# A SchNet-style message kernel: every filter product with the weights stationary over 512 edges, and the edge sum moved from TensorE to GpSimd factors and a VectorE accumulation

**Profiler page.** The page is one execution under the profiler, slowest core; times in us unless marked ns, Lnnn a source line. Parts: engine busy times, 40 slices in busy tenths (PEclk is TensorE's granted clock), DMA queues, the critical chain, the costliest instruction groups (busy, mean ns, idle before and its releaser), DMA issues.

```text
span 3495.5 us, 105411 instructions
## 1 busy us (share of the span) xinstructions
PE 3472.2 (99%) x37522; PEld 3050.4 (87%) x37522; DVE 3090.5 (88%) x5920; ACT 3178.2 (91%) x3209; POOL 1539.8 (44%) x1487
## 2 busy tenths in 40 slices
PE   8999999999999999999999999999999999999999
PEld 6888888888888888888888888888888888888887
DVE  7888888888888888888888888888888888888888
ACT  8999999999999999999999999999999999999998
POOL 4444444444444444444444444444444444444443
PEclk9999999999999999999999999999999999999999
DMA  5333333343333333333333333333333333333331
GB/s 132 76 75 89 87 76 76 78 91 82 75 81 83 87 76 75 89 85 77 76 77 91 83 75 79 83 89 76 75 89 84 79 76 76 89 86 75 77 84 42
DMA packets 69372, 283.99 MB, mean 81 GB/s; under 512 B 11376, under 2 KB 36208, under 8 KB 36336
## 3 DMA queue, kind: packets, MB, share of 16 engines
q1 hardware_dynamic: 69360, 283.85, 35.8%
HBM read 279.61 MB, written 4.19 MB: 81 GB/s over the span
## 4 chain that ended last, share of the span: by engine, by line
PE 99%; DVE 0%; DMA 0%; issue 0%; SPq 0%; POOL 0%; DVEq 0%; ACT 0%
PE filt_ps L601 53%; PE z_ps L589 27%; PE y_ps L621 15%; PE slot_ps L642 1%; PE slot_ps L631 1%; PE slot_ps L638 1%; PE y_ps L612 1%; PE slot_ps L628 0%; PE slot_ps L635 0%; DMA weights_sb<-weights 0%; DVE parts L400 0%; POOL parts L270 0%; DVE xn L327 0%; SPq L205 0%; DVE parts L406 0%
## 5 line engine op out<-in xcount | busy, mean ns | idle before, releaser
L270 POOL TENSOR_TENSOR parts<-gauss,parts 64x512 fp32r<-64x512 f32 x1027 | 1330.3, 1295 | 1724.3 <-DVE parts L400 1724.3
L601 PEld LDWEIGHTS filt_ps<-weights_sb,h 128*128 128x128 f32 x16384 | 1954.9, 192 | 85.6 <-issue 40.7
L601 PE MATMUL filt_ps<-weights_sb,h 128*128 128x128 f32 x16384 | 2014.4, 276 | 1.4 <-DVE rf L336 0.7
L518 ACT ACTIVATE soft<-z_ps,weights_sb 128x1024 f32<-128x1024 f32 x1025 | 1140.2, 1112 | 285.0 <-PE z_ps L589 268.8
L420 DVE TENSOR_TENSOR msg<-filt_ps,rf 128x512 f32<-128x512 f32 x2048 | 1342.8, 687 | 47.8 <-PE filt_ps L601 12.8
L555 ACT ACTIVATE h<-soft 128x1024 f32<-128x1024 f32 x1024 | 1077.5, 1052 | 12.2
L400 DVE CAST parts<-gauss 64x512 fp32r<-64x512 f32 x2054 | 864.0, 421 | 66.5 <-issue 18.1
L406 DVE TENSOR_TENSOR parts<-gauss,parts 64x512 fp32r<-64x512 f32 x1027 | 709.3, 691 | 32.1
L589 PE MATMUL z_ps<-parts,w_high 128*128 128x512 f32 x2052 | 731.1, 437 | 2.9 <-DVE parts L406 2.1
L589 PE MATMUL z_ps<-parts,w_low 128*128 128x512 f32 x2052 | 643.4, 395 | 0.0
L506 ACT ACTIVATE sq<-dist_wide,weights_sb 128x1024 f32<-128x1024 f32 x515 | 587.7, 1141 | 8.5 <-DMA weights_sb<-weights 8.0
(11 more groups left out here) (50 smaller groups left out, 513.3 us busy)
## 6 DMA issues: line engine op xcount, KB each, us to landing
dist_wide<-distances SPq DMA_DIRECT2D x516, 512.0 KB, 6.2
x_sb<-x_t SPq DMA_DIRECT2D x65, 64.0 KB, 1.8
adj_sb<-adj_t SPq DMA_DIRECT2D x65, 64.0 KB, 1.8
out_t<-out_sb SPq DMA_DIRECT2D x64, 64.0 KB, 1.6
weights_sb<-weights SPq DMA_DIRECT2D x1, 545.5 KB, 6.8
```

The costliest lines, as they stand in the source:

```text
L270: nc.gpsimd.tensor_tensor(parts[0:M, buf, 1, :], gauss[M:2 * M, n % 4, :], parts[M:2 * M, buf, 1, :].bitcast(fp32), ALU.subtract).then_inc ...
L518: nc.scalar.activation(soft[:, buf, :], z_ps[:, buf, :], ACT.Exp, bias=b1_col[:, 0:1]).then_inc(exp_done, 1)
L601: last = nc.tensor.matmul(filt_ps[:, u, c * F:(c + 1) * F], h[:, buf, k:k + N], w2_sb[:, :], start=True, stop=True)
```

**Starting point.**

- measured time, median of 3: 3498.07 us (3497.36 to 3499.25)
- span of the profiled execution: 3495.5 us
- PE busy, of the span: 3472.2 us, 99%
- PEld (weight loads): 3050.4 us, 87%
- ScalarE (ACT): 3178.2 us, 91%
- VectorE (DVE): 3090.5 us, 88%
- GpSimd (POOL): 1539.8 us, 44%
- DMA queue, share of 16 engines: 35.8%, 283.85 MB

**Task.**

```python
def ssp(x): return jax.nn.softplus(x) - LN2

def _L0_gnn_ref(r, e, A, W1, b1, W2, b2, Wa, Wd1, bd1, Wd2, bd2):
    diff = e[:, :, :, None] - offsets                 # 64 offsets
    g = jnp.exp(coeff * diff * diff)
    h = ssp(jnp.einsum('bijg,fg->bijf', g, W1) + b1)  # first filter
    Wf = jnp.einsum('bijf,gf->bijg', h, W2) + b2      # second filter
    rf = jnp.einsum('bjd,fd->bjf', r, Wa)
    Am = A[:, :, :, None]
    Wf = Wf * Am
    y = jnp.einsum('bjf,bijf->bif', rf, Wf * Am)
    y = ssp(jnp.einsum('bif,df->bid', y, Wd1) + bd1)
    return jnp.einsum('bid,ed->bie', y, Wd2) + bd2

h = jnp.maximum(_layernorm(x, axis=-1), 0.0)
out = x + _L0_gnn_ref(h, adj, adj, W1, b1, W2, b2, Wa, Wd1, bd1, Wd2, bd2)
```

**Patch.** Both filters now take the weights as the stationary operand and 512 edges as the moving one. The first filter is a plain float32 product from 64 partitions (half the array's rows), four per pair, without the split into high and low parts. The second filter is one float32 product of 128x512 per half tile, four per pair, and its result has the features on the partitions. The multiplication by `rf` and the sum over j with `diag` on TensorE are gone. GpSimd squares the distances and the kernel stores them to device memory; from there a new DMA broadcasts them over all 128 partitions. GpSimd multiplies these by the transposed node features into `factor`, and VectorE adds b2 to the filter's result, multiplies by `factor` and accumulates over 128 edges at a time, 16 instructions per pair. ScalarE takes a pair (2048 columns) with one exponential and one logarithm. `z_ps` and `filt_ps` have four banks each and `z_ps` is no longer doubled; the distances arrive by pair in a ring of four.

The diff of the buffers, the loads, GpSimd, VectorE, ScalarE and TensorE, cut to what the loop runs:

```diff
         hd = sb("hd", [P, N])
         out_sb = sb("out_sb", [P, F])
 
-        dist_wide = sb("dist_wide", [P, QUARTERS, QT, HALF])
+
+        dist_wide = sb("dist_wide", [P, RING, 2, HALF])
+        sq_wide = sb("sq_wide", [P, RING, 2, 2, HALF])
         sq = sb("sq", [P, 2, 2, HALF])
-        gauss = sb("gauss", [P, 4, HALF])
-        parts = sb("parts", [P, 2, 2, HALF], fp32r)
-        soft = sb("soft", [P, 2, 2 * HALF])
-        h = sb("h", [P, 2, 2 * HALF])
-        msg = sb("msg", [P, 4, 2, HALF])
-
-
-        z_ps = ps("z_ps", [P, 2, 2 * HALF])
-        slot_ps = ps("slot_ps", [P, P])
-        filt_ps = ps("filt_ps", [P, 2, HALF])
-        y_ps = ps("y_ps", [P, HALF])
+        gauss = sb("gauss", [P, 2, 2, HALF])
+        soft = sb("soft", [P, CHUNKS * HALF])
+        h = sb("h", [P, 2, CHUNKS, HALF])
+        factor = sb("factor", [P, R_RING, 2, HALF])
+        product = sb("product", [P, CHUNKS, HALF])
+
+        z_ps = ps("z_ps", [P, CHUNKS, HALF])
+        filt_ps = ps("filt_ps", [P, CHUNKS, HALF])
+        z_all = z_ps[:, :, :].rearrange("p c e -> p (c e)")
+        slot_a, slot_b = z_ps[:, CHUNKS - 1, 0:P], z_ps[:, CHUNKS - 1, P:2 * P]
...
+            def load_dist(b, p):
+
+                t = 2 * (p % 2)
                 for u in range(2):
-                    sp.dma_start(dist_wide[u * M:(u + 1) * M, k, :, :],
-                                 distances[source, k, u, :, :].partition_broadcast(M)).then_inc(wide_in[k], 16)
-
-            def batch(b, following, stores):
-
-                for k in range(QUARTERS):
-
-                    sp.wait_ge(sq_done, PAIRS * b + QT // 2 * (k + 1))
-                    load_wide(k, b + 1)
-                    if k == 1:
-
-                        sp.wait_ge(diag_set, QUARTERS * (b + 1) + 1)
+                    sp.dma_start(dist_wide[u * M:(u + 1) * M, p % RING, :, :],
+                                 distances[b, p // 2, u, t:t + 2, :].partition_broadcast(M)).then_inc(dist_in[p % RING], 16)
+
+            def store_squares(b):
+                sp.wait_ge(adj_squared, b + 1)
+                flat = squares[b, :, :, :, :].rearrange("k u t (r e) -> (k u t r) e", e=N)
+                sp.dma_start(flat, adj_sq[:, :]).then_inc(squares_stored, 16)
+
+            def load_squares(b, p):
+                t = 2 * (p % 2)
+                sp.dma_start(sq_wide[:, p % RING, :, :, :],
+                             squares[b, p // 2, :, t:t + 2, :].partition_broadcast(P)).then_inc(sq_in[p % RING], 16)
+
+            def batch(b, following, last):
+                for p in range(PAIRS):
+                    g = b * PAIRS + p
+                    ahead = p + 6
+                    if not last or ahead < PAIRS:
+                        sp.wait_ge(sq_done, g + 3)
+                        load_dist(b + ahead // PAIRS, ahead % PAIRS)
+                    if p == 2 and not last:
+                        store_squares(b + 1)
+                    ahead = p + RING
+                    if not last or ahead < PAIRS:
+                        if ahead == PAIRS:
+                            sp.wait_ge(squares_stored, 16 * (b + 2))
+                        sp.wait_ge(factor_done, 2 * g + 2)
+                        load_squares(b + ahead // PAIRS, ahead % PAIRS)
+                    if p == SLOT_FIRST + 1 and following is not None:
+
+                        sp.wait_ge(xn_done, b + 1)
+                        sp.wait_ge(adj_squared, b + 1)
+                        sp.wait_ge(rstd_done, b + 1)
                         load(following, b % 2)
...
-            def rf_by_b2(b, count):
-                pool.wait_ge(slot_done, count)
-                nc.gpsimd.tensor_tensor(rf_b2[:, :], rf[:, b % 2, :], b2_all[:, :], ALU.mult).then_inc(rf_b2_done, 1)
-
-            def split_low(tile, n, buf):
-
-                pool.wait_ge(high_done, 2 * tile + 2)
-                nc.gpsimd.tensor_tensor(parts[0:M, buf, 1, :], gauss[M:2 * M, n % 4, :],
-                                        parts[M:2 * M, buf, 1, :].bitcast(fp32), ALU.subtract).then_inc(low_done[1], 1)
...
+            def square_adj(b, stored):
+
+                if stored is not None:
+                    pool.wait_ge(squares_stored, stored)
+                nc.gpsimd.tensor_tensor(adj_sq[:, :], adj_sb[:, b % 2, :], adj_sb[:, b % 2, :],
+                                        ALU.mult).then_inc(adj_squared, 1)
+
+            def take_rft(b):
+                pool.drain()
+                pool.wait_ge(slot_done, slots_before(b))
+                nc.gpsimd.tensor_tensor(rft[:, :], rft_next[:, :], zeros[:, :], ALU.add).then_inc(rft_set, 1)
+                pool.wait_ge(rft_set, b + 1)
+
+            def factors(b, n):
+
+                t = b * TILES + n
+                p = n // 2
+                pool.wait_ge(sq_in[p % RING], loads_of(b, p, 1))
+                pool.wait_ge(filt_taken, TAKEN_CREDIT - 2 * (R_RING - 1) + 2 * t)
+                nc.gpsimd.tensor_tensor(
+                    factor[:, n % R_RING, :, :].rearrange("p u (c j) -> p u c j", c=GROUPS),
+                    sq_wide[:, p % RING, :, n % 2, :].rearrange("p u (c j) -> p u c j", c=GROUPS),
+                    rft[:, None, None, :].broadcast_to([P, 2, GROUPS, N]), ALU.mult).then_inc(factor_done, 1)
+
+            def batch(b, last):
+                take_rft(b)
                 for n in range(TILES):
-                    split_low(TILES * b + n + 3, n + 3, (n + 1) % 2)
-                    others = n in (STEP_LOADED, SLOT_RF + 1, *QUARTER_STEPS)
-                    if others:
-                        pool.drain()
-                    if n == STEP_LOADED:
-
+                    factors(b, n)
+                    if last:
+                        continue
+                    if n == 2 * STEP_STATS + 1:
                         pool.wait_ge(batch_in, LOADS * (b + 2))
                         norm_help(b + 1)
-                    if n == SLOT_RF + 1:
-                        rf_by_b2(b + 1, slot_count(b, SLOT_RF))
-                    if n in QUARTER_STEPS:
-                        q = QUARTER_STEPS.index(n)
-
-                        pool.wait_ge(summed, MSG_CREDIT + 2 * TILES * b + 2 * QT * (q + 1))
-                        set_diag(b + 1, q)
-                    if others:
-                        pool.drain()
+                    if n == 2 * STEP_SQUARE_A + 1:
+                        square_adj(b + 1, 16 * (b + 1))
+
+            pool.wait_ge(batch_in, LOADS)
+            square_adj(0, None)
+            pool.wait_ge(weights_in, WEIGHTS)
+            pool.wait_ge(cleared, 4)
+            norm_help(0)
+            with pool.Fori(0, B - 1) as b:
+                batch(b, False)
+            batch(B - 1, True)
 
...
+            def slot(b, p, last):
+
+                if p == SLOT_FIRST:
+                    dve.wait_ge(slot_ready, slots_before(b) + 2 - last)
+                    take_hidden(slot_b)
+                    if not last:
+                        take_x(slot_a)
+                if p == SLOT_SECOND:
+                    dve.wait_ge(slot_ready, slots_before(b) + 4 - 2 * last)
+                    take_out(b + 3, slot_b, 16 * b + 16)
+                    if not last:
+                        take_rf(b + 1, slot_a)
+
+            def take_y(b):
+                dve.wait_ge(filt_taken, TAKEN_CREDIT + CHUNKS * PAIRS * b)
+                nc.vector.tensor_copy(yt[:, :], y_now[:, :]).then_inc(y_ready, 1)
...
-            def split_high(b, n):
-
-
-                dve.wait_ge(gauss_done, PAIRS * b + n // 2 + 1)
-                for u in range(2):
-                    own_half = slice(u * M, (u + 1) * M)
-                    nc.vector.tensor_copy(parts[own_half, n % 2, u, :], gauss[own_half, n % 4, :]).then_inc(high_done, 1)
-
-            def split_low(tile, n):
-
-
-                dve.wait_ge(high_done, 2 * tile + 1)
-                nc.vector.tensor_tensor(parts[M:2 * M, n % 2, 0, :], gauss[0:M, n % 4, :],
-                                        parts[0:M, n % 2, 0, :].bitcast(fp32), ALU.subtract).then_inc(low_done[0], 1)
-
-            def messages(t, b, n):
-
-                buf = n % 4
-                slot(b, n)
-
-                dve.wait_ge(z_ready, t + 2)
-                split_high(b, n + 3)
-                for u in range(2):
-
-                    dve.wait_ge(filt_ready, 2 * t + u + 1)
-                    dve.wait_ge(summed, 2 * t + u + 1)
-                    nc.vector.tensor_tensor(msg[:, buf, u, :].rearrange("p (c f) -> p c f", c=GROUPS),
-                                            filt_ps[:, u, :].rearrange("p (c f) -> p c f", c=GROUPS),
-                                            rf[:, b % 2, None, :].broadcast_to([P, GROUPS, F]),
-                                            ALU.mult).then_inc(msg_done, 1)
-
-            def take_sum(b):
-
-                dve.wait_ge(summed, MSG_CREDIT + 2 * TILES * (b + 1))
-                nc.vector.tensor_copy(y_sb[:, :], y_ps[:, 0:F]).then_inc(y_done, 1)
+            def chunk(b, p, c):
+
```

(244 more changed lines are left out.)

284 lines of the change are left out of this document (98 added, 186 removed).

**Forecast.** The prediction took DMA to bind: about 822 MB at 226 GB/s take about 3640 us, and start and end add about 20 us, giving 3660 us, with 3400 to 3850 as the range.

**After the run.** Change in run time: +6.9%.

The kernel with the change takes 3739.63 us (median of four, 3730.29 to 3748.99) against 3498.3 us before: 1.069 times as long, 95% interval 1.0672 to 1.0709. That lies in the forecast range, 80 us above the forecast.

What follows compares the result with a forecast made beforehand.

Steps and rivals of the forecast that it cites:

- the loads as the bound: DMA queue: loads of distances and broadcast squares, with small transfers about 822 MB, expected to bind at about 3640 us.
- the rate of the loads: DMA rate taken as 226 GB/s, from the whole-span ratio before, 81 GB/s at 35.8%; full-queue windows gave 253 and 215.
- The bytes: DMA traffic: squares broadcast over 128 partitions 537 MB, distances 271 MB, with the small transfers about 822 MB.
- 3640 us: DMA floor: 822 MB at 226 GB/s take about 3640 us, which four-deep rings do not lower.
- The engines' terms: Per pair: TensorE 5.4 us if overlapping, ScalarE about 6.1, VectorE 5.6 plus about 0.3, up to 6.5, GpSimd at most 5.2.
- The other side that the forecast named: Loads at 250 GB/s or more and overlapping first-filter products: VectorE and ScalarE set about 3310 us; chance of faster 0.27.
- ScalarE's own term of 6.1: ScalarE: two 1024-column passes, 2.2 us, merged into one of 2048 save a fixed part; about 6.1 us per pair.
- its term for the loads: DMA on the faster side: a steady stream at 250 GB/s or more needs 3290 us.

**Why the prediction had the direction right and the cause wrong.**

**The main cause.** The forecast was 3660 us with the loads as the bound, 822 MB at 226 GB/s; 3739.6 us were measured, against 3498.3 us before. The direction was right, the cause was not. What made the kernel slower is VectorE standing still while the instructions of its own loop were fetched again. Its loop over the graphs holds 17104 / 64 = 267 recorded instructions per graph instead of 92, because each 512 edges take four accumulating products and four reads of the accumulator. Behind each jump back VectorE stood 7.7 us ahead of the graph's first product and 2.7 us a little later, and the instruction queue moved 321 packets (2.63 MB) instead of 7. With two instructions per 512 edges instead of eight the gaps were gone, the instruction queue moved 8 packets in all, and the kernel took 3315 us, although VectorE worked 347 us longer: 424 us less, and 5% faster than before. With the same instructions and the same loads in a loop over two graphs half of the gaps were left (30) and the kernel took 3446 us.

**Why a fetch costs so much.** The same change that lengthened the body filled the DMA engines. With three quarters of the squares' bytes left out (one run) the same 321 packets of instructions were fetched, but the gaps were 3.1 us and next to nothing, and the kernel took 3288 us. So two things had to meet: a body that is fetched again, and a queue of loads that makes the fetch slow. The short body alone gives 424 us, the lighter loads alone 452 us, both together 541 us (3198 us).

**How a gap becomes lost pace.** The filter results have four banks. When VectorE stops, for 7.1 us in the graph looked at, TensorE fills them and idles 4.1 us, its granted clock falls to the lower level, 1.2 GHz, and the six matmul records behind take 5.49 us instead of 2.8. Then VectorE works off what has piled up: TensorE waits 0.6 us more for a free bank, and its next six records take 3.44 us, at the upper level again. It also waits 0.4 us for the normalisation of the next graph, but so it does in the first graph, with no jump before it. In the graph behind a jump three pairs together took 12.0 us more than at the steady pace; in the first graph 4.0 us. The difference, 8.0 us, is what the jump cost there; over the run, half the jumps gave 9.2 us for each one saved.

**The step that failed: the rate of the loads.** The bytes were right to 0.1% (822.76 MB). The rate, 226 GB/s from the busy share before, was too low: in windows of 11 to 20 us away from the stall the queue moved 248 to 293 GB/s, and with the short body, where it was busy over the whole span, 249 GB/s. That is a floor near 3300 us, not 3640 us. And this floor did not bind in the changed kernel, whose mean of 221 GB/s was an effect of the stalls: ScalarE waited 0.2 us for the large loads in the whole run, GpSimd 2.5 us. The agreement of 3640 us with the measurement is chance.

**The engines' terms.** They were too high rather than too low. ScalarE's pair is 5.64 us, forecast as 6.1: what stands behind the two 2048-column passes starts 1.85 and 1.80 us after them. VectorE's products start 0.27 us apart, 4.3 us per pair, where 5.6 to 6.5 had been formed from the 350 ns that one instruction lasts; the read of the accumulator (83 ns) lies inside the 0.27 us. GpSimd's two products are 4.7 us, forecast as at most 5.2. TensorE's first filter does run side by side on the two halves of the array: four products of 64 rows in 1.99 us, four of 128 rows in 3.70 us, 5.6 us per pair, forecast as 5.4. The other side that the forecast named was 3310 us: loads at 250 GB/s or more (3290 us), overlapping products, and VectorE and ScalarE at 6.3 to 6.5 us per pair, which ScalarE's own term of 6.1 does not give. The short body measured 3315 us, with the loads as what others waited for; that is near its term for the loads, in a kernel with another VectorE body, and ScalarE's pair was 5.64 us.

**What was not in the sum at all.** It had terms for work and bytes and none for the length of an instruction stream. It also left out that VectorE and GpSimd get in each other's way: with GpSimd at 67% the clamp of 128x128 lasted 2291 ns instead of 221 and the normalisation 1613 ns instead of 347, and ScalarE waited 127 us for the clamp. With the clamp in the form that also writes an accumulator it lasted 280 ns and the kernel took 3665 us, 75 us less, although the combining step behind it rose from 468 to 1545 ns. The Trainium skill, "SBUF — State Buffer", section "Who interferes with whom", says that `tensor_scalar` in a two-port mode and a GpSimd instruction take turns for the whole of an instruction, and that the form with an accumulator is exempt; the 2291 and 280 ns beside GpSimd's 2371 ns agree.

**What stays open.** The second gap, 2.7 us before the aggregate of the statistics, went with the short body and with the lighter loads, so it goes with the fetch; why it stands just there was not tried. How long a body may be was not tried either, nor whether the saved time depends on the number of instructions or on their bytes. Why the fetch takes 7.7 us beside full DMA engines and 3.1 us at half the load was not followed packet by packet.

**What to carry to other kernels.**

Count the instructions of each engine's loop body before and after a change, and look at the instruction queue: if its packets grow with the passes, the body is fetched anew, and on a core whose DMA engines are full that can cost more than the work saved. A long gap put down to "issue" that stands at the same place of every pass is the mark of it; unrolling once (half the jumps) and shortening the body (fewer instructions, even if they do more work) told it here from the loads and from VectorE's own work. And a mean rate of transfer over a span is a floor only if someone waits for the transfers: look first at who does.

**What the runs showed of the hardware that was not expected.**

- A refetch of a VectorE loop body delayed it by 7.7 us and 2.7 us with the DMA engines full (248 to 293 GB/s away from the gaps), and by 3.1 us and nothing at a DMA share of 0.50.
- Loads that broadcast rows of device memory to 64 and 128 partitions held 249 GB/s over 3.3 ms with the engines busy throughout; the busy share of the lightly used queue before (81 GB/s at 35.8%) had pointed to 226.
- After 4.1 us of idleness the granted TensorE clock was 0.50 (1.2 GHz) for the 5.5 us that follow, with 1.00 in the window before the idle time and 0.94 over the span.
- Products of 128 columns with a read of the accumulator behind each start 0.27 us apart, while one is recorded as lasting 0.35 us and the read 0.08 us. No run here has them without the read.
